# Scores and attention outputs in groups of two chunks, on a new layout of the eight PSUM banks

## The chip, the cores and the metric

The kernel runs on one NeuronCore of a Trainium2 chip. The metric is the time of one execution on the device, in microseconds (us). Engines are named as in the profile: PE is TensorE's matmul side and PEld its weight loads, DVE is VectorE, ACT is ScalarE, POOL is GpSimd, SP is SyncE with its DMA queue.

## What is computed

64 graphs of 128 nodes with 512 features go through two layers. Cut to what matters:

```python
h = relu(layernorm(x))                       # x: (64, 128, 512)
alpha = relu((h @ wq) @ (h @ wk).T) * (adj != 0)
x = x + softmax(alpha, axis=1) @ (h @ weight)
h = relu(layernorm(x))
q, k, v = h @ Wq + bq, h @ Wk + bk, h @ Wv + bv          # 16 heads of 32
scores = where(adj == 0, -inf, q @ k.T / sqrt(32))
x = x + (softmax(scores, axis=-1) @ v) @ Wo + bo
```

## The kernel before

Graphs are taken two at a time (a pair), so there are 32 pairs; a step of the main loop works on pair g in the attention layer and, interleaved with it, on pair n = g + 1 in the graph layer. Features are cut into four chunks c of 128, and a chunk holds four heads of 32 features. Chunk c of graph b is unit u = 2c + b: one unit is the four heads' scores of one graph, 128 x 512 numbers. There are 8 units in a pair and four buffers (SLOTS) for them.

The big products are split in two parts, high and low, so that each is three matmuls per chunk: `by_columns` (12 matmuls with 256 moving columns, both graphs at once; L655 to L657) makes t = h (wq wk^T), q and k, transposed; `by_rows` (12 matmuls with 512 columns, one graph; L643 to L645) makes hw, v and the output projection o. The matrix m = wq wk^T is formed once at the start. In fp32 without a split, and so in two passes each, run: the scores (`scores`, L756), 8 matmuls per chunk, each on the 32 rows of the array that hold its head's features and each writing another of the banks `head` 0 to 3; the products of probabilities and v (`probs_v`, L774), 8 per chunk, each on 32 columns of the array; alpha (L695) and alpha times hw (L717). Transposes of the probabilities (`transpose_probs`, L765), four per unit, of x (L667) and of the edges (L700) use an identity.

Around a unit the chain is: scores on PE; mask and scale into `probs` (DVE, L524); row maximum (DVE, L527); exponential, four heads (ACT, L353); reciprocal and product, "normalise" (DVE, L533, L535); transpose (PE, L765); copy to `probsT` (ACT, L359); product with v (PE, L774). The result of a chunk is split by `att_hi` (ACT, L364) and `att_lo` (DVE, L541). It then goes into `project_o`, and `residual1` (DVE, L549) adds it to xs, which is stored. In the graph layer `copy_t` (L314), `mask_alpha` (L488 to L497), `scale_hw` (L328) and `residual0` (L508) play these parts. `place_qk` (L344, L346) moves q and k out of PSUM with their biases, `copy_v` (L339) v.

PSUM has eight banks. Four are `head`: scores of a chunk use all four, then two of them take the transposed probabilities and a third the attention output. So a chunk's scores wait until the chunk before has left them (waits in `scores`). The other four, p, q, r, s, go round among all projections.

The order of the work is written out by hand, once per engine, in that engine's `step`; engines meet through semaphores only, and each engine does its list strictly in order. `over_pairs` runs steps 0 and 29 to 31 apart and the rest in a loop of two. `more` is false in the last step, `more2` in the last two.

## Time and profile before

| | us |
|---|---|
| three runs, median (lowest to highest) | 1687.48 (1684.92 to 1695.24) |
| the profiled execution | 1682.51 |
| its span, first to last instruction | 1680.7 |
| PE busy | 1632.3, 97% |
| DVE busy | 1072.4, 64% |
| ACT busy | 921.1, 55% |
| POOL busy | 122.0, 7% |

The durations of PE overlap: a matmul is shown from its start to a modelled end, and the next one starts before that. What a matmul costs the stream is therefore the distance of two starts, which is read from the timeline. A group of 8 fp32 matmuls appears as 16, one for each pass.

### The profile page before, as it was taken

The page shows a single profiled execution, that of the slowest core. Times are in us where ns is not written, and L with a number is a line of the kernel's source. Part 1 is how long each engine was busy: PE and PEld are TensorE (multiplying, and loading weights), DVE is VectorE, ACT ScalarE, POOL GpSimd, SP SyncE. Part 2 cuts the span into 40 slices and gives each one's busy share as a digit, 9 for nine tenths or more (in the row PEclk, how much of TensorE's full clock was granted, in tenths as well). Part 3 has the DMA queues.
Part 4 walks back from the last instruction along what each step waited for, and adds up shares of the span by engine and source line. Part 5 has one row for each costly group of instructions (what it writes and reads, how often), then busy time and mean ns, then how long its engine had stood idle before and what let it go on. Part 6 is the DMA issues. An engine that isn't in the chain of part 4 may idle for free.

```text
span 1680.7 us, 35404 instructions
## 1 busy us (share of the span) xinstructions
PE 1632.3 (97%) x13312; PEld 1354.0 (81%) x13312; DVE 1072.4 (64%) x2185; ACT 921.1 (55%) x3154; POOL 122.0 (7%) x103
## 2 busy tenths in 40 slices
PE   7899999999999999999999999999999999999996
PEld 4788888888888888888888888888888888888884
DVE  4566666666666766666766666766666766666753
ACT  4355655655655655655655655655655555655553
POOL 0000000000000000000000000000000000000000
PEclk9999999999999999999999999999999999999997
DMA  5000000000000000000000000000000000000000
GB/s 200 17 26 19 28 17 27 28 25 16 28 16 27 28 25 16 28 16 28 28 25 16 28 16 28 28 25 16 28 16 28 28 25 16 28 16 29 26 14 13
DMA packets 31565, 45.77 MB, mean 27 GB/s; under 512 B 3248, under 2 KB 11440, under 8 KB 31536
## 3 DMA queue, kind: packets, MB, share of 16 engines
q1 hardware_dynamic: 29808, 45.10, 7.8%
q10 hardware_dynamic: 1728, 0.27, 0.1%
q8 instruction: 20, 0.33, 0.1%
q14 instruction: 9, 0.07, 0.0%
HBM read 28.58 MB, written 16.78 MB: 27 GB/s over the span
## 4 chain that ended last, share of the span: by engine, by line
PE 74%; DVE 11%; ACT 10%; issue 3%; DMA 1%; DVEq 0%; POOL 0%; ACTq 0%
ACT probs L353 9%; PE head L765 7%; PE head L774 4%; PE p L655 4%; PE q L643 4%; PE head L756 4%; PE s L695 4%; PE p L657 4%; PE p L656 4%; PE q L645 4%; PE q L644 4%; DVE probs L535 3%; DVE nmax L527 3%; DVE probs L524 3%; PE q L655 2%
## 5 line engine op out<-in xcount | busy, mean ns | idle before, releaser
L353 ACT ACTIVATE probs<-probs,nmax 128x128 f32<-128x128 f32 x1024 | 397.0, 391 | 265.3 <-DVE nmax L527 265.3
L524 DVE SCALAR_TENSOR_TENSOR probs<-head,mask_add 128x512 f32<-128x512 f32 x256 | 174.8, 683 | 46.0 <-PE head L756 44.8
L541 DVE SCALAR_TENSOR_TENSOR attT_lo<-head,bv,attT_hi 128x256 fp32r<-128x256 f32 x128 | 61.8, 483 | 212.2 <-ACT attT_hi L364 212.1
L353 ACT ACTIVATION_READ_ACCUMULATOR probs<-probs,nmax 128x1 f32 x1024 | 193.6, 189 | 0.0
L765 PEld LDWEIGHTS head<-ident,probs 128*128 128x128 f32 x1024 | 116.0, 141 | 94.1 <-DVE probs L535 47.6
L765 PE MATMUL head<-ident,probs 128*128 128x128 f32 x1024 | 160.5, 280 | 23.6 <-DVE probs L535 20.4
L535 DVE TENSOR_TENSOR probs<-probs,rsums 128x512 f32<-128x512 f32 x256 | 177.2, 692 | 8.8
L527 DVE TENSOR_REDUCE nmax<-probs 128x4 f32<-128x512 f32 x256 | 175.7, 686 | 8.8
L359 ACT ACTIVATE probsT<-head 128x512 f32<-128x512 f32 x256 | 148.1, 593 | 39.7 <-PE head L765 39.4
L533 DVE RECIPROCAL rsums<-sums 128x4 f32<-128x4 f32 x256 | 45.6, 178 | 191.0 <-ACT probs L353 191.0
L260 POOL TENSOR_TENSOR rstd<-var_eps,minus_half 128x2 f32<-128x2 f32 x64 | 44.6, 696 | 1459.7 <-DVE var_eps L447 1459.7
L364 ACT ACTIVATE attT_hi<-head,bv 128x256 fp32r<-128x256 f32 x128 | 60.9, 476 | 117.1 <-PE head L774 117.1
L655 PE MATMUL p<-hT_hi,wq_hi 128*128 128x256 f32 x384 | 118.2, 308 | 1.1 <-DVE hT_lo L513 1.1
L655 PE MATMUL p<-hT_hi,wk_hi 128*128 128x256 f32 x384 | 112.0, 292 | 0.0
L657 PE MATMUL p<-hT_hi,wq_lo 128*128 128x256 f32 x384 | 108.5, 283 | 0.0
L656 PE MATMUL p<-hT_lo,wk_hi 128*128 128x256 f32 x384 | 108.4, 282 | 0.0
L656 PE MATMUL p<-hT_lo,wq_hi 128*128 128x256 f32 x384 | 108.2, 282 | 0.0
L657 PE MATMUL p<-hT_hi,wk_lo 128*128 128x256 f32 x384 | 108.2, 282 | 0.0
L344 ACT ACTIVATE qT<-p,bq 128x256 f32<-128x256 f32 x96 | 45.0, 468 | 95.8 <-PE p L657 95.8
L756 PEld LDWEIGHTS head<-kT,qT 32*128 32x128 f32 x2048 | 69.1, 186 | 34.5 <-issue 30.2
L756 PE MATMUL head<-kT,qT 32*128 32x128 f32 x2048 | 93.5, 297 | 1.2 <-DVE attT_lo L541 1.2
L774 PE MATMUL head<-probsT,v 128*32 128x128 f32 x2048 | 83.3, 281 | 1.4 <-ACT probsT L359 1.4
(166 smaller groups left out, 4264.0 us busy)
## 6 DMA issues: line engine op xcount, KB each, us to landing
x_in_sb<-in_x SPq DMA_DIRECT2D x32, 512.0 KB, 3.4
out_x<-xs SPq DMA_DIRECT2D x32, 512.0 KB, 2.8
adj_sb<-in_adj SPq DMA_DIRECT2D x32, 128.0 KB, 2.1
probs<-in_L_gnn_wq SPq DMA_DIRECT2D x1, 1024.0 KB, 5.9
probsT<-in_L_gnn_wk SPq DMA_DIRECT2D x1, 1024.0 KB, 8.5
probs<-in_L_gnn_weight SPq DMA_DIRECT2D x1, 1024.0 KB, 5.5
probsT<-in_L_gnn_Wq SPq DMA_DIRECT2D x1, 1024.0 KB, 6.4
probs<-in_L_gnn_Wk SPq DMA_DIRECT2D x1, 1024.0 KB, 5.0
```

Source lines behind the costliest of these rows:

```text
L353: last = nc.scalar.activation(probs[:, s, j], probs[:, s, j], ACT.Exp, bias=nmax[:, s, j:j + 1], accum_out=sums[:, s, j:j + 1])
L359: nc.scalar.activation(probsT[:, u % SLOTS].rearrange("p h q -> p (h q)"), head_bank[:, u % PAIR], ACT.Copy).then_inc(probsT_ready, 1)
L524: nc.vector.scalar_tensor_tensor(probs[:, s], head_bank[:, :, b * P:(b + 1) * P], SCALE, mask_b, ALU.mult, ALU.add).then_inc(score_masked, 1)
L527: nc.vector.tensor_reduce(nmax[:, s], probs[:, s], AXIS.X, ALU.max, negate=True).then_inc(max_ready, 1)
L535: nc.vector.tensor_tensor(probs[:, s], probs[:, s], rsums[:, s].rearrange("p (h a) -> p h a", a=1).to_broadcast([P, HC, P]), ALU.mult).the ...
L643: nc.tensor.matmul(bank_out[:], hi[:, c, b], weight_hi[:, c], start=(c == 0), stop=False)
L655: nc.tensor.matmul(region, weight_hi[:, c, cols], h_hi, start=(c == 0), stop=False)
L656: nc.tensor.matmul(region, weight_hi[:, c, cols], h_lo, start=False, stop=False)
L657: last = nc.tensor.matmul(region, weight_lo[:, c, cols], h_hi, start=False, stop=(c == C - 1))
L756: last = nc.tensor.matmul(head_bank[:, j, chunk(b)], qT[rows, c % 2, b], kT[rows, c % 2, b], start=True, stop=True)
L765: last = nc.tensor.transpose(head_bank[:, u % PAIR, chunk(j)], probs[:, u % SLOTS, j], ident[:])
L774: last = nc.tensor.matmul(head_bank[DH * j:DH * (j + 1), PV, chunk(b)], v[:, b, head * DH:(head + 1) * DH], probsT[:, (c * PAIR + b) % SLO ...
```

## The change

Two chunks are now one half of a pair. `scores` takes a half: 16 matmuls (32 passes) that fill the four banks 0 to 3 completely, twice per pair in place of four groups of 8. `probs_v` likewise takes a half, writes to a bank of its own (4 or 5), and `att_hi` and `att_lo` follow once per half, each with two instructions under one wait and one signal. qT and kT keep all four chunks in place of two. The masking and the row maximum of a unit, until now one after the other, are separate entries in DVE's list.

The second half of a pair's outputs, its o projection, its last addition and its store move into the next step (`prev` is true where there is one), where they lie between the next pair's scores and its transposes. In turn q and k of chunks 0 to 2 and the x0 transpose and the split of h of the next but one pair are done at the end of a step, and v within it. The parts of `project_v`, `project_hw` and `project_o`, which were cut in pieces to fill gaps, are whole. All eight banks are laid out anew, with other waits before each reuse; the layer norms' statistics have two buffers; on SP the store goes ahead of the load of x, and on POOL the inverse root ahead of the addition of bo. The lists of all engines are new. ACT's list in a step now begins with `copy_t`, `att_hi` of the pair before and the first exponentials; the rest of ACT's and DVE's lists follows the same pattern and is described where the prediction needs it. The diff is cut to its core.

```diff
-        head_bank = ctx.enter_context(nc.psum_tensor("head", [P, HC, D], F32))
-        PV = 2
-        def bank(name):
-            return ctx.enter_context(nc.psum_tensor(name, [P, D], F32))
-        p_bank, q_bank, r_bank, s_bank = bank("p"), bank("q"), bank("r"), bank("s")
-        x0_bank, t_bank, x1_bank = [q_bank, r_bank], [q_bank, r_bank], [p_bank, q_bank]
-        hw_bank, v_bank, o_bank = [q_bank, p_bank], [q_bank, s_bank], [r_bank, s_bank]
-        qk_bank = [p_bank, p_bank, p_bank, s_bank]
-        m_bank = [p_bank, s_bank]
+        banks = ctx.enter_context(nc.psum_tensor("banks", [P, 8, D], F32))
+        tr_bank = [7, 7, 4, 7, 0, 3, 6, 7]
+        qk_bank = [1, 3, 6, 7]
+        pv_bank = [4, 5]
+        x0_bank, x1_bank, t_bank = [1, 2], [1, 2], [7, 6]
+        hw_bank, v_bank, o_bank = [5, 6], [5, 4], [5, 6]
+        edge_bank, alpha_bank = 4, 6
+        m_bank = [0, 3]
...
                 if more2:
                     load_adj(g + 2)
+                if prev:
+                    store(g - 1, 1 - parity)
+                if more2:
                     load_x(g + 2)
-                store(g, parity)
             over_pairs(sp, step)
+            store(pairs - 1, (pairs - 1) % 2)
             sp.wait_ge(stored, 16 * pairs)
...
-            def att_hi(g, c):
-                wait(act, pv_done, g, C, c + 1)
-                nc.scalar.activation(attT_hi[:, c].rearrange("p b n -> p (b n)"), head_bank[:, PV, 0:PAIR * P],
-                                     ACT.Identity, bias=bv[:, c:c + 1]).then_inc(att_hi_ready, 1)
+            def att_hi(g, half):
+                wait(act, pv_done, g, 2, half + 1)
+                for c in (2 * half, 2 * half + 1):
+                    cols = slice(c % 2 * PAIR * P, (c % 2 + 1) * PAIR * P)
+                    last = nc.scalar.activation(attT_hi[:, c].rearrange("p b n -> p (b n)"),
+                                                banks[:, pv_bank[half], cols], ACT.Identity, bias=bv[:, c:c + 1])
...
-            def step(g, parity, more, more2):
+            place_qk(0, 1)
+            relu_h0(1)
+            place_qk(0, 2)
+            def step(g, parity, prev, more, more2):
                 n = g + 1
+                if more:
+                    copy_t(n, 0)
+                if prev:
+                    att_hi(g - 1, 1)
                 exp_scores(g, 0)
-                place_qk(g, 1)
+                if more:
+                    copy_t(n, 1)
                 exp_scores(g, 1)
-                if more:
-                    relu_h0(n)
+                place_qk(g, 3)
+                exp_scores(g, 2)
+                copy_probsT(g, 0)
+                exp_scores(g, 3)
+                if more:
+                    exp_alpha(n)
+                copy_probsT(g, 1)
...
-                s, c, b = u % SLOTS, u // PAIR, u % PAIR
-                wait(dve, score_done, g, C, c + 1)
+                s, i = u % SLOTS, u % SLOTS
+                b = u % PAIR
+                wait(dve, score_done, g, 2, u // SLOTS + 1)
                 wait(dve, tr_done, g, UNITS, u + 1 - SLOTS)
                 mask_b = mask_add[:, parity, b:b + 1].to_broadcast([P, HC, P])
-                nc.vector.scalar_tensor_tensor(probs[:, s], head_bank[:, :, b * P:(b + 1) * P],
+                nc.vector.scalar_tensor_tensor(probs[:, s], banks[:, 0:HC, i * P:(i + 1) * P],
                                                SCALE, mask_b, ALU.mult, ALU.add).then_inc(score_masked, 1)
+            def row_max(g, u):
+                s = u % SLOTS
                 wait(dve, score_masked, g, UNITS, u + 1)
                 nc.vector.tensor_reduce(nmax[:, s], probs[:, s], AXIS.X, ALU.max,
                                         negate=True).then_inc(max_ready, 1)
...
-            def step(g, parity, more, more2):
+            def step(g, parity, prev, more, more2):
                 n = g + 1
                 mask_scores(g, parity, 0)
                 mask_scores(g, parity, 1)
-                normalise(g, 0)
-                normalise(g, 1)
-                if more:
-                    split_h0(n)
+                row_max(g, 0)
+                row_max(g, 1)
+                if prev:
+                    att_lo(g - 1, 1)
+                if more:
                     masks(n, 1 - parity)
-                att_lo(g, 0)
                 mask_scores(g, parity, 2)
                 mask_scores(g, parity, 3)
-                normalise(g, 2)
-                normalise(g, 3)
-                att_lo(g, 1)
+                row_max(g, 2)
+                normalise(g, 0)
+                row_max(g, 3)
+                normalise(g, 1)
...
+            def project_v(g, b, more):
+                if b == 0 and more:
+                    wait(pe, x1_ready, g, 2, 3)
+                elif b == 0:
+                    wait(pe, y_ready, g, 2, -1)
+                else:
+                    wait(pe, probsT_ready, g, UNITS, 3)
+                by_rows(banks[:, v_bank[b]], hT1_hi, hT1_lo, b, v_hi, v_lo).then_inc(v_done, 1)
...
+            def scores(g, half, more):
+                wait(pe, qk_ready, g, 4, 2 * half + 2)
+                if half == 0:
+                    wait(pe, probsT_ready, g, UNITS, -3)
+                    if more:
+                        wait(pe, hT0_ready, g, 2, 4)
+                else:
+                    wait(pe, score_masked, g, UNITS, SLOTS)
+                for i in range(2):
+                    c = 2 * half + i
+                    for b in range(PAIR):
+                        for j in range(HC):
+                            rows = slice(DH * j, DH * j + DH)
+                            last = nc.tensor.matmul(banks[:, j, chunk(i * PAIR + b)], qT[rows, c, b], kT[rows, c, b],
+                                                    start=True, stop=True)
+                last.then_inc(score_done, 1)
...
-            def scores(g, c):
-                wait(pe, qk_ready, g, 4, c + 1)
-                wait(pe, score_masked, g, UNITS, c * PAIR)
-                wait(pe, probsT_ready, g, UNITS, c * PAIR)
-                wait(pe, att_split, g, C, c)
-                for b in range(PAIR):
-                    for j in range(HC):
-                        rows = slice(DH * j, DH * j + DH)
-                        last = nc.tensor.matmul(head_bank[:, j, chunk(b)], qT[rows, c % 2, b], kT[rows, c % 2, b],
-                                                start=True, stop=True)
-                last.then_inc(score_done, 1)
...
-            def probs_v(g, c):
-                wait(pe, probsT_ready, g, UNITS, c * PAIR + PAIR)
+            def probs_v(g, half):
+                wait(pe, probsT_ready, g, UNITS, half * SLOTS + SLOTS)
                 wait(pe, v_ready, g, 2, 2)
-                for b in range(PAIR):
-                    for j in range(HC):
-                        head = c * HC + j
-                        last = nc.tensor.matmul(head_bank[DH * j:DH * (j + 1), PV, chunk(b)],
-                                                v[:, b, head * DH:(head + 1) * DH],
-                                                probsT[:, (c * PAIR + b) % SLOTS, j], start=True, stop=True)
+                for i in range(2):
+                    for b in range(PAIR):
+                        for j in range(HC):
+                            head = (2 * half + i) * HC + j
+                            last = nc.tensor.matmul(banks[DH * j:DH * (j + 1), pv_bank[half], chunk(i * PAIR + b)],
+                                                    v[:, b, head * DH:(head + 1) * DH],
+                                                    probsT[:, i * PAIR + b, j], start=True, stop=True)
                 last.then_inc(pv_done, 1)
...
+            def project_o(g, b, next_alpha):
+                wait(pe, att_split, g, 2, 2)
+                if b == 1 and next_alpha:
+                    wait(pe, alpha_masked, g, 1, 3)
+                elif b == 1:
+                    wait(pe, qk_ready, g, 4, min(7, 4 * (pairs - g)))
+                by_rows(banks[:, o_bank[b]], attT_hi, attT_lo, b, o_hi, o_lo).then_inc(o_done, 1)
...
-            project_q(0, 0)
-            project_k(0, 0)
-            project_v(0, 0, 0, C)
-            def step(g, parity, more, more2):
+            for c in (0, 1):
+                project_q(0, c)
+                project_k(0, c)
+            transpose_x0(1)
+            project_q(0, 2)
+            project_k(0, 2)
+            def step(g, parity, prev, more, more2):
                 n = g + 1
-                scores(g, 0)
-                project_q(g, 1)
-                project_k(g, 1)
-                if more:
-                    transpose_x0(n)
-                project_v(g, 1, 0, 2)
-                transpose_probs(g, 0)
-                project_v(g, 1, 2, C)
-                transpose_probs(g, 1)
-                project_q(g, 2)
-                probs_v(g, 0)
-                project_k(g, 2)
-                scores(g, 1)
+                scores(g, 0, more)
+                if prev:
+                    probs_v(g - 1, 1)
                 if more:
                     project_t(n, 0)
                     project_t(n, 1)
-                    project_t(n, 2)
-                transpose_probs(g, 2)
-                if more:
-                    project_t(n, 3)
-                transpose_probs(g, 3)
-                if more:
-                    project_hw(n, 0, 0, 2)
-                probs_v(g, 1)
+                    wait(pe, tT_ready, n, 2, 1)
+                project_q(g, 3)
+                project_k(g, 3)
+                if prev:
+                    project_o(g - 1, 0, more)
                 if more:
                     alpha_product(n)
-                scores(g, 2)
-                if more:
-                    project_hw(n, 0, 2, C)
-                    project_hw(n, 1, 0, C)
-                    wait(pe, alpha_masked, n, 1, 1)
-                project_q(g, 3)
-                if more:
+                transpose_probs(g, 0, more)
+                scores(g, 1, more)
+                transpose_probs(g, 1, more)
+                if prev:
+                    project_o(g - 1, 1, more)
+                if more:
+                    project_hw(n, 0)
+                transpose_probs(g, 2, more)
+                if more:
+                    project_hw(n, 1)
                     alpha_hw(n, 0)
-                transpose_probs(g, 4)
+                transpose_probs(g, 3, more)
                 if more:
                     alpha_hw(n, 1)
-                transpose_probs(g, 5)
-                project_k(g, 3)
-                probs_v(g, 2)
-                project_o(g, 0, 0, 2, more)
-                scores(g, 3)
-                project_o(g, 1, 0, 2, more)
+                project_v(g, 0, more)
+                project_v(g, 1, more)
                 if more:
                     transpose_x1(n)
-                project_o(g, 0, 2, 3, more)
-                project_o(g, 1, 2, 3, more)
-                transpose_probs(g, 6)
+                transpose_probs(g, 4, more)
+                probs_v(g, 0)
+                transpose_probs(g, 5, more)
+                transpose_probs(g, 6, more)
                 if more:
                     project_q(n, 0)
                     project_k(n, 0)
-                transpose_probs(g, 7)
-                if more:
-                    project_v(n, 0, 0, 2)
-                probs_v(g, 3)
-                if more:
-                    project_v(n, 0, 2, C)
-                project_o(g, 0, 3, C, more)
-                project_o(g, 1, 3, C, more)
+                    project_q(n, 1)
+                    project_k(n, 1)
+                if more2:
+                    transpose_x0(n + 1)
+                transpose_probs(g, 7, more)
+                if more:
+                    project_q(n, 2)
+                    project_k(n, 2)
             over_pairs(pe, step)
+            probs_v(pairs - 1, 1)
+            project_o(pairs - 1, 0, False)
+            project_o(pairs - 1, 1, False)
```

On PE before, in the middle of a step of the loop (head is the scores' bank, r and s are banks): one chunk's attention outputs, the alpha product and edge transposes, then the third chunk's scores, 8 matmuls.

```order
L774 MATMUL head<-probsT,v 32x128 x8
L695 MATMUL s<-tT,hT 128x128 x8
L700 MATMUL r<-ident,edge 128x128 x2
L187 REGISTER_ALU
L756 MATMUL head<-kT,qT 128x128 x8
```

On PE now, at the beginning of a step in the loop (banks is all of PSUM): the first half's scores, directly followed by the second half's outputs of the pair before, then t.

```order
L810 MATMUL banks<-kT,qT 128x128 x16
L188 ISA x2
L849 MATMUL banks<-probsT,v 32x128 x16
L188 REGISTER_ALU
L188 ISA
L691 MATMUL banks<-hT_hi,m_hi 128x256
```

And on PE now, in the middle of the step, from the alpha product to the transposes of units 0 and 1, with the second half's scores between them.

```order
L735 MATMUL banks<-tT,hT 128x128 x8
L188 REGISTER_ALU
L742 MATMUL banks<-ident,edge 128x128 x2
L188 REGISTER_ALU x2
L838 MATMUL banks<-ident,probs 128x128 x4
L188 REGISTER_ALU
L810 MATMUL banks<-kT,qT 128x128 x16
L188 REGISTER_ALU
L838 MATMUL banks<-ident,probs 128x128 x4
```

The scores stood in groups of 8 with other work on either side, and stand in groups of 16, once next to a group of outputs.

On DVE before, at the beginning of a step: units 0 and 1 are masked, reduced and normalised before anything else.

```order
L524 SCALAR_TENSOR_TENSOR probs<-head,mask_add 128x512
L187 REGISTER_ALU
L527 TENSOR_REDUCE nmax<-probs 128x4
L187 REGISTER_ALU
L524 SCALAR_TENSOR_TENSOR probs<-head,mask_add 128x512
L187 REGISTER_ALU
L527 TENSOR_REDUCE nmax<-probs 128x4
L533 RECIPROCAL rsums<-sums 128x4
L535 TENSOR_TENSOR probs<-probs,rsums 128x512
```

And on DVE now: the low parts of the last pair's attention and the masks of the next graphs come ahead of the first normalisation.

```order
L540 SCALAR_TENSOR_TENSOR probs<-banks,mask_add 128x512
L188 REGISTER_ALU
L540 SCALAR_TENSOR_TENSOR probs<-banks,mask_add 128x512
L188 REGISTER_ALU
L546 TENSOR_REDUCE nmax<-probs 128x4
L188 REGISTER_ALU
L546 TENSOR_REDUCE nmax<-probs 128x4
L188 ISA
L562 SCALAR_TENSOR_TENSOR attT_lo<-banks,bv,attT_hi 128x256 x2
L188 ISA
L479 TENSOR_SCALAR edge<-adj_sb 128x256
```

The two low parts moved ahead of unit 0's normalisation, which follows only after the masks of units 2 and 3.

## Rows read from the trace of the kernel before

**Rows 1.** The page: busy time of PE, and its granted clock in 40 slices.
```profile
PE 1632.3 (97%) x13312; PEld 1354.0 (81%) x13312; DVE 1072.4 (64%) x2185; ACT 921.1 (55%) x3154; POOL 122.0 (7%) x103
...
PEclk9999999999999999999999999999999999999997
```

**Rows 2.** Windows: set-up, first pair, two middle pairs, last pair.
```profile
core 0: us, PE busy (x) PEld busy (x) DVE busy (x) ACT busy (x) POOL busy (x), PEclk, DMA share, GB/s
0.00:65.50 65.50, 48.38 (x214) 33.53 (x214) 29.25 (x46) 23.90 (x32) 5.20 (x11) 0.92 0.41 137
65.50:115.50 50.00, 49.71 (x415) 41.81 (x414) 31.47 (x65) 28.85 (x99) 3.79 (x3) 1.00 0.05 14
872.30:922.70 50.40, 49.94 (x415) 41.73 (x414) 32.97 (x69) 28.23 (x98) 3.79 (x3) 1.00 0.07 23
922.70:973.20 50.50, 50.01 (x415) 41.69 (x414) 33.14 (x69) 28.19 (x98) 3.79 (x3) 1.00 0.06 23
1629.00:1681.00 52.00, 35.07 (x269) 27.27 (x268) 21.72 (x40) 22.26 (x83) 0.00 (x0) 0.76 0.06 21
```

**Rows 3.** PE's waits: us in total, times, longest.
```profile
PE head L765 <- DVE probs L535: 20.4, 40, 4.2
```

**Rows 4.** Timeline of PE, 905 to 910: start, us, instruction.
```profile
905.24 0.27 PE L656 MATMUL s<-hT_lo,wk_hi 128*128 128x256 f32 x1
...
906.43 0.28 PE L657 MATMUL s<-hT_hi,wk_lo 128*128 128x256 f32 x1
906.64 0.65 PE L774 MATMUL head<-probsT,v 128*32 128x128 f32 x16
907.21 0.51 PE L643 MATMUL r<-wo_hi,attT_hi 128*128 128x512 f32 x1
907.55 0.40 PE L644 MATMUL r<-wo_lo,attT_hi 128*128 128x512 f32 x1
...
908.48 0.40 PE L645 MATMUL r<-wo_hi,attT_lo 128*128 128x512 f32 x1
908.81 0.73 PE L756 MATMUL head<-kT,qT 32*128 32x128 f32 x16
909.47 0.50 PE L643 MATMUL s<-wo_hi,attT_hi 128*128 128x512 f32 x1
909.80 0.39 PE L644 MATMUL s<-wo_lo,attT_hi 128*128 128x512 f32 x1
```

**Rows 5.** Timeline of PE at 909.20, 909.32 and 909.44: passes then running.
```profile
909.02 0.40 PE L756 MATMUL head<-kT,qT 32*128 32x128 f32 x8
...
909.13 0.40 PE L756 MATMUL head<-kT,qT 32*128 32x128 f32 x8
...
909.25 0.29 PE L756 MATMUL head<-kT,qT 32*128 32x128 f32 x4
```

**Rows 6.** Timeline of PE around the transposes of three units.
```profile
879.81 0.40 PE L645 MATMUL s<-wv_hi,hT_lo 128*128 128x512 f32 x1
...
880.92 0.28 PE L656 MATMUL p<-hT_lo,wq_hi 128*128 128x256 f32 x1
...
913.01 0.40 PE L645 MATMUL s<-wo_hi,attT_lo 128*128 128x512 f32 x1
...
914.51 0.28 PE L656 MATMUL p<-hT_lo,wq_hi 128*128 128x256 f32 x1
...
917.25 0.60 PE L765 MATMUL head<-ident,probs 128*128 128x128 f32 x4
```

**Rows 7.** Groups by line: count, busy us, mean ns of one, idle before.
```profile
L353 ACT ACTIVATE probs<-probs,nmax 128x128 f32<-128x128 f32 x1024 | 397.0, 391 | 265.3 <-DVE nmax L527 265.3
L524 DVE SCALAR_TENSOR_TENSOR probs<-head,mask_add 128x512 f32<-128x512 f32 x256 | 174.8, 683 | 46.0 <-PE head L756 44.8
L359 ACT ACTIVATE probsT<-head 128x512 f32<-128x512 f32 x256 | 148.1, 593 | 39.7 <-PE head L765 39.4
L508 DVE TENSOR_TENSOR xs<-x_in_sb,q 128x512 f32<-128x512 f32 x32 | 21.8, 681 | 4.0 <-PE q L717 4.0
```

297 lines of the change are left out of this document (157 added, 140 removed).

## The prediction

> **What bounds the kernel now.** I read the page first: TensorE (PE) is busy for 97% of the span at full clock, VectorE (DVE) 64%, ScalarE (ACT) 55% [rows 1]. A kernel like this gets faster only if PE's own stream gets shorter. Then the windows: a middle pair of graphs takes 50.40 us and the next 50.50, mean 50.45, and of each all but half a microsecond is counted busy; in front stand 65.5 us of set-up, the first pair takes 50.0, and the last 51.7 us of the 1680.7 are one pair with idle gaps at a mean clock of 0.76 [rows 2]. So 65.5 + 50.0 + 30 x 50.45 + 51.7 = 1680.7. The list of waits shows one that matters on PE, for the normalised probabilities before a transpose, 20.4 us [rows 3]. Most of the gain has to hide inside "busy", so I read starts, not durations, in the timeline.
>
> There the regular spacing of PE is 0.119 us for a 256-column matmul (905.24 to 906.43 is ten steps) and 0.232 for a 512-column one (907.55 to 908.48 is four) [rows 4]. A scores group (8 matmuls of four 32-row strips, shown as 16 passes) breaks it. The matmul before it starts at 908.48, the second one after it at 909.80: 1.32 us, less two regular steps of 0.232, is 0.86 for the group. Inside, the passes run in waves of four that start at 908.81, 909.02, 909.13 and 909.25 [rows 4, 5]: a wave costs 0.112 when the group is running, 4 waves 0.45. The other 0.41 is entry and exit: 0.10 more before it, 0.10 on the first wave, 0.11 behind the last, 0.10 on the matmul after next. The attention-output group (8 matmuls on 32-column strips) reads the same way: 906.43 to 907.55 is 1.12, less 0.119 and 0.232, is 0.77; the rest beyond 4 waves of 0.11 is 0.33.
>
> The Trainium skill, TensorEngine Tiling (Array Packing), section Tiling Modes, says that a change of tiling mode, not of tile, drains the engine. The trace agrees: the extra 0.41 and 0.33 us stand at the group's two ends and none of it between waves.
>
> **The change part by part.** Times are per pair of graphs.
>
> Grouping. Four scores groups become two of 16 matmuls, and four attention-output groups become two. No matmul is removed. Two scores groups cost 2 x 0.86 today and one double one 0.86 + 0.45 = 1.31: 0.41 saved, twice, is 0.81 (unrounded). For the outputs 2 x 0.77 against 0.77 + 0.44: 0.33 saved, twice, is 0.67. Together 1.48 us.
>
> Adjacency. The first scores group now stands directly before the previous pair's second output group. One exit and one entry fall together. At most one entry and one "matmul after next" go (0.20), at least nothing, since the array still goes from row strips to column strips; I take 0.10, the middle.
>
> The transposes that wait. Two of the eight probability transposes stop PE today. The second unit's: 879.81 to 880.92 is 1.11, against 0.23 + 4 x 0.11 + 0.12 = 0.79 with nothing waited for (the four at 917.25, unwaited, take 0.60: three steps of 0.11 and one duration of 0.27): 0.32 lost. The seventh's: 913.01 to 914.51 is 1.50, so 0.71 lost [rows 6]. Sum 1.03, and 0.1 is scattered. In the changed order there is far more PE work between a score and its transpose. To see whether the stalls go, and no others come, I laid the new PE order out from the step's start with the prices above: scores 1.3; outputs of the last pair to 2.5; t to 8.2; q3, k3 to 11.0; o0 to 13.8; alpha and edge to 15.8; transpose 0 to 16.3; second scores 17.6; transpose 1 to 18.0; o1 to 20.8; hw0 to 23.6; transpose 2 to 24.0; hw1 26.8; then alpha x hw and transpose 3 to 29.0; v0 31.8; v1 34.5; x1 transposes 35.4; transpose 4, outputs, transposes 5 and 6 to 38.0; q0 k0 q1 k1 to 43.6; x0 44.5; transpose 7 to 44.9; q2 k2 to 47.8.
>
> Against that I put ACT and DVE in their new orders, with about 1.55 us for the exponentials of one unit (four of 0.39 that follow one another closely), 0.7 for a masked score, a row maximum or a normalisation, and 0.6 for a bank copied [rows 7]. ACT's first work in a step is now the copy of t, and it can't start before t's first half is done at 5.6. Behind it stand the high part of the last pair's attention (to 6.9) and the first exponentials (6.9 to 8.4). DVE, which has done two masks and two maxima by 3.9, waits for that high part until 6.9: about 3 us of new idle time on DVE. Behind it: low part 7.8, next graph's masks 9.4, two more score masks 10.6, normalisation 0 at 12.0. PE wants it at 15.8, so 3.8 us are left. Normalisation 1 ends 13.5 and is wanted at 17.6. Normalisation 6 ends 35.2, wanted at 37.5; 7 ends 41.8, wanted at 44.5. Both stalls go: 1.03 saved, nothing late next.
>
> The tight places of the new order are three. v0 reuses the bank that the first graph-layer residual reads: that graph's alpha x hw starts at 26.8, ends 27.9, the addition (0.68) ends 28.6, and v0 is due at 29.0: 0.35 left. The outputs at 35.85 need v1 copied: v1's last pass ends 34.8, the copy 0.60, so 35.4: 0.4 left. o1 needs alpha masked: done 17.0, due 18.0. If one of these is late by 0.5 it costs 0.5 per pair, 15 us in all.
>
> Moved edits off PE. The store of a pair goes behind the next step's work and ahead of the load of x on SyncE's queue; the load waits longer anyway (for the second residual, 29.9, against the output's last addition at 22). xs is written again by the second residual at 27.9, some 6 us after the store is issued. The split of h moves to the end of DVE's step, done at 47.5, wanted at 50.3. Double buffers for layer-norm statistics add no instruction. DVE and ACT keep their instruction counts but for ACT's and DVE's high and low parts, which were four waits and are two. GpSimd's inverse root is no longer behind the bias addition. I cost all of it at nothing: DVE is busy for 33 of 50 us, ACT for 28 [rows 2].
>
> **The sum.** Per pair 50.45 - 1.48 - 0.10 - 1.03 = 47.84. Ahead of the loop PE now also does q1, k1, q2, k2 (48 x 0.119 = 5.7) and an x0 transpose (0.9) but not v0 (2.8): 65.5 + 3.8 = 69.3. The first step has no outputs and no o of a pair before: 47.84 - 1.2 - 5.6 + 0.1 = 41.1. Then 29 x 47.84 = 1387.4, and one step without x0 transposes, 47.0. The last step, laid out the same way, reaches its last outputs at 25.2, waits 2.0 for their high and low parts, and does the two o: 24 x 0.232 = 5.6 at full clock, or nearer 10 at the lower clock of the end (the last window's mean is 0.76 [rows 2]), then an addition and the store. That is 37 to 41; I take 38.5, against 51.7 today. Span: 69.3 + 41.1 + 1387.4 + 47.0 + 38.5 = 1583.3. The profiled execution took 1682.5 for a span of 1680.7, so 1585.1 for one like it; the median of the runs shown, 1687.5, is 1.003 times the profiled one, which makes 1590.
>
> **Rivals.**
> A new wait. One of the three tight places, or the late start of ACT and DVE in each step, is missed by 1 to 1.5 us. For it: 0.35 us is less than my placing is good for. Against it: the next ones have over 1 us. 31 x 1.25 = 39 more: 1629.
> The added half of a group gains little. If the 0.41 and 0.33 go with each eight matmuls and not with the entry, grouping saves nothing: 31 x 1.58 = 49 more, 1639. Against it: the waves inside a group are spaced 0.11 with no sign of a repeating cost. The Trainium skill, TensorE: Matmul & The Clock Gate, section "Wait — 56ns, not 53.3ns?", gives some 62 ns per MATMUL for the sequencer where the engine decodes in software; the 16 added passes of a group would then take 0.99 us in place of 0.45, which by that page would make an estimated 1657. The trace has 16 passes in 0.46 us, below 30 ns each, but perhaps out of a filled queue.
> Slower. Beyond the first eight, matmuls of a group don't run four abreast, since the queue has run dry. Unpacked, a 128-column pass costs 0.11 (as a transpose's), two per matmul, so eight added ones 1.75 in place of 0.45: +1.3 in each of four groups, 5.2 per pair, and 31 x 5.2 = 161 more: 1751. It decides from 0.65 us per group on, where all 2.61 saved are used up. Nothing in the group of today shows it.
> The change doesn't do what it says: the order on PE has 16 scores in a row, so that is excluded.
>
> **Chances.** Forecast 0.73; a new wait 0.13; grouping gains little 0.08; slower 0.03; others 0.03. A measurement tells 1%, 17 us, from no change. Faster by over 1% (below 1670) is the first three and a part of the others: 0.94; within 1%: 0.03; slower: 0.03. The forecast's own spread is the tail (3 us either way), the adjacency (3) and my reading of spacings (0.2 per pair, 6): 1576 to 1604. To leave out no more than 2 in 10 with the new wait in it, I reach from 1572 to 1630.
>
> **What would show it.** Right: a middle pair of 47.8 us; a scores group of 32 passes with its waves still 0.11 apart; no wait for probabilities in PE's list in the middle of the run; DVE waiting 3 us per pair for the high part of attention. Wrong: a wave gap of 0.2 in mid group, a matmul line of v or a transpose with idle time before it in each pair, or a middle pair above 49.

## The result, and the profile after

The changed kernel takes 1569.63 us (median of 4 runs, 1569.4 to 1572.15), the kernel before 1686.2 us on the same chip: ratio 0.9305, 95% interval 0.9274 to 0.9336. It is faster, by 117 us. The prediction was 1590 us with a range from 1572 to 1630: the sign was right, the time lies 2.4 us below the range. The profiled execution took 1572.15 us for a span of 1570.4.

First the page after: busy times of the engines, the clock of PE in 40 slices, and the queue of instructions.

```profile
PE 1547.0 (99%) x13312; PEld 1361.9 (87%) x13312; DVE 1088.6 (69%) x2185; ACT 905.7 (58%) x3154; POOL 120.7 (8%) x103
...
PEclk9999999999999999999999999999999999999999
...
q8 instruction: 20, 0.33, 0.1%
```

PE has the same 13312 passes as before [rows 1] and 85 us less busy time: what went is mostly the spacing between their starts, which "busy" counts. Now the windows, the same stretches as [rows 2] and the last but one step.

```profile
core 0: us, PE busy (x) PEld busy (x) DVE busy (x) ACT busy (x) POOL busy (x), PEclk, DMA share, GB/s
0.00:67.20 67.20, 51.01 (x255) 37.98 (x255) 32.97 (x48) 25.95 (x36) 5.16 (x11) 0.95 0.39 133
67.20:108.20 41.00, 41.00 (x363) 36.80 (x362) 31.24 (x64) 26.94 (x96) 3.75 (x3) 1.00 0.06 18
868.20:915.70 47.50, 47.50 (x419) 42.10 (x418) 33.56 (x69) 27.73 (x98) 3.75 (x3) 1.00 0.07 25
915.70:963.20 47.50, 47.50 (x419) 42.09 (x418) 33.56 (x69) 27.74 (x98) 3.75 (x3) 1.00 0.07 25
1485.72:1532.30 46.58, 46.58 (x411) 41.06 (x410) 29.67 (x61) 26.77 (x96) 3.09 (x2) 1.00 0.04 13
1532.30:1570.40 38.10, 30.89 (x289) 25.15 (x288) 21.32 (x42) 21.77 (x84) 0.00 (x0) 0.94 0.08 28
```

A middle pair takes 47.50 us in place of 50.45, the first 41.0 in place of 50.0, the tail 38.1 in place of 51.7, the set-up 67.2 in place of 65.5. The span fell by 110.3 us: 85.5 in 29 middle pairs, 9.0 in the first step, 13.6 in the tail and 3.9 in the step ahead of it, less 1.7 given back in the set-up. Part of the tail's gain is clock: its mean is 0.94 where it was 0.76.

The waits after: PE's for probabilities, and DVE's longest.

```profile
PE banks L838 <- DVE probs L554: 0.3, 1, 0.3
...
DVE attT_lo L562 <- ACT attT_hi L375: 92.7, 33, 6.7
```

The 20.4 us of [rows 3] are 0.3. DVE waits 2.8 us per pair for the high part of attention (3 was predicted), and in the middle of the run PE waits for neither it nor ACT.

The timeline of PE where the pair begins: scores of a half, outputs, t.

```profile
867.97 0.28 PE L693 MATMUL banks<-hT_hi,wk_lo 128*128 128x256 f32 x1
868.18 1.17 PE L810 MATMUL banks<-kT,qT 32*128 32x128 f32 x32
869.28 1.08 PE L849 MATMUL banks<-probsT,v 128*32 128x128 f32 x32
870.29 0.38 PE L691 MATMUL banks<-hT_hi,m_hi 128*128 128x256 f32 x1
870.51 0.28 PE L692 MATMUL banks<-hT_lo,m_hi 128*128 128x256 f32 x1
```

And the same timeline at 868.30, 868.66 and 869.02: passes then running.

```profile
868.18 0.39 PE L810 MATMUL banks<-kT,qT 32*128 32x128 f32 x4
...
868.39 0.51 PE L810 MATMUL banks<-kT,qT 32*128 32x128 f32 x12
...
868.84 0.40 PE L810 MATMUL banks<-kT,qT 32*128 32x128 f32 x8
```

From 868.39 to 868.84 are four waves of 0.112, as in the short group [rows 4, 5]: the eight added matmuls run four abreast. The two groups together, 867.97 to 870.51, take 2.54, less 0.119 and 0.119 of regular steps: 2.30. By the prediction's own prices it is 1.31 + 1.21 - 0.10 = 2.42. So by this row the neighbours share 0.22 and not 0.10, if each group by itself costs what the prediction put.

### The profile page after: what moved, and what is told of

Same layout as the page of the kernel before. It is cut to its first block, busy times and chain, and to the rows that moved or that the text cites. A ratio compares the mean times of both kernels' runs of the same rounds, so it can differ in the third digit from the quotient of the medians.

```text
span 1570.4 us, 35339 instructions
## 1 busy us (share of the span) xinstructions
PE 1547.0 (99%) x13312; PEld 1361.9 (87%) x13312; DVE 1088.6 (69%) x2185; ACT 905.7 (58%) x3154; POOL 120.7 (8%) x103
## 4 chain that ended last, share of the span: by engine, by line
PE 98%; DMA 1%; DVE 1%; ACT 0%; issue 0%; POOL 0%; ACTq 0%; DVEq 0%
PE banks L691 12%; PE banks L693 12%; PE banks L692 12%; PE banks L680 11%; PE banks L681 11%; PE banks L679 11%; PE banks L838 8%; PE banks L810 4%; PE banks L849 4%; PE banks L735 4%; PE banks L703 4%; PE banks L756 3%; PE banks L882 0%; PE banks L742 0%; PE banks L872 0%; DMA probs<-in_L_gnn_wq 0%
## 5 line engine op out<-in xcount | busy, mean ns | idle before, releaser
L540 DVE SCALAR_TENSOR_TENSOR probs<-banks,mask_add 128x512 f32<-128x512 f32 x256 | 170.1, 685 | 91.5 <-PE banks L838 56.0
L368 ACT ACTIVATE probsT<-banks 128x512 f32<-128x512 f32 x256 | 144.7, 592 | 86.8 <-PE banks L838 84.8
L838 PE MATMUL banks<-ident,probs 128*128 128x128 f32 x1024 | 151.9, 276 | 0.3 <-DVE probs L554 0.3
L691 PE MATMUL banks<-hT_hi,wq_hi 128*128 128x256 f32 x512 | 150.4, 294 | 1.3 <-DVE hT_lo L528 1.3
L691 PE MATMUL banks<-hT_hi,m_hi 128*128 128x256 f32 x512 | 146.6, 286 | 1.4 <-DVE m_lo L582 1.4
L693 PE MATMUL banks<-hT_hi,wq_lo 128*128 128x256 f32 x512 | 145.0, 283 | 0.0
L692 PE MATMUL banks<-hT_lo,wq_hi 128*128 128x256 f32 x512 | 144.8, 283 | 0.0
L691 PE MATMUL banks<-hT_hi,wk_hi 128*128 128x256 f32 x512 | 144.8, 283 | 0.0
L693 PE MATMUL banks<-hT_hi,wk_lo 128*128 128x256 f32 x512 | 144.8, 283 | 0.0
L692 PE MATMUL banks<-hT_lo,wk_hi 128*128 128x256 f32 x512 | 144.7, 283 | 0.0
```

The costliest lines, as they stand in the source:

```text
L368: nc.scalar.activation(probsT[:, u % SLOTS].rearrange("p h q -> p (h q)"), banks[:, tr_bank[u]], ACT.Copy).then_inc(probsT_ready, 1)
L540: nc.vector.scalar_tensor_tensor(probs[:, s], banks[:, 0:HC, i * P:(i + 1) * P], SCALE, mask_b, ALU.mult, ALU.add).then_inc(score_masked, 1)
L691: nc.tensor.matmul(region, weight_hi[:, c, cols], h_hi, start=(c == 0), stop=False)
L692: nc.tensor.matmul(region, weight_hi[:, c, cols], h_lo, start=False, stop=False)
L693: last = nc.tensor.matmul(region, weight_lo[:, c, cols], h_hi, start=False, stop=(c == C - 1))
L838: last = nc.tensor.transpose(banks[:, tr_bank[u], chunk(j)], probs[:, u % SLOTS, j], ident[:])
```

## Experiments

"A pair" is the distance between the alpha products of two successive pairs in the middle of the run. All kernels compute the whole reference. e8 and e12 alter the kernel before, all others the changed one. The times of e11 are those of one execution.

| run | median us (range) | ratio to before (95%) | a pair, us |
|---|---|---|---|
| e1_split_s1 | 1589.82 (1586.6 to 1591.2) | 0.9419 (0.9382 to 0.9457) | 48.03 |
| e2_split_v0 | 1574.74 (1573.4 to 1580.2) | 0.9342 (0.9302 to 0.9383) | 47.61 |
| e3_apart | 1578.45 (1578.1 to 1579.1) | 0.9358 (0.9323 to 0.9393) | 47.77 |
| e4_groups_of_8 | 1621.8 (1621.4 to 1622.6) | 0.9616 (0.958 to 0.9652) | 49.10 |
| e5_pool_back | 1571.98 (1571.6 to 1576.4) | 0.9333 (0.9269 to 0.9397) | 47.50 |
| e6_merged_pool | 1677.98 (1675.6 to 1685.6) | 0.996 (0.9925 to 0.9995) | 48.4 and 54 to 56 |
| e7_max_beside | 1571.09 (1570.0 to 1573.3) | 0.9326 (0.9262 to 0.939) | 47.50 |
| e8_b_t1_later | 1680.79 (1673.6 to 1692.8) | 0.9973 (0.9935 to 1.0011) | 50.29 |
| e9_merged_moved | 1598.96 (1596.5 to 1601.1) | 0.9484 (0.9456 to 0.9511) | 48.33 |
| e10_merged_spread | 1661.6 (1660.5 to 1662.4) | 0.9858 (0.9832 to 0.9884) | 50.8, six of them 49.2 |
| e11_loop_moved | 1662.01 (one run) | | 47.5 and 53 to 55 |
| e12_before_moved | 1711.55 (1709.2 to 1717.1) | 1.0192 (1.0166 to 1.0218) | 50.4 and 52 to 54 |

**e1: the second half's scores in two groups.**

```diff
-                transpose_probs(g, 0, more)
-                scores(g, 1, more)
+                scores_chunk(1, 0)
+                transpose_probs(g, 0, more)
+                scores_chunk(1, 1).then_inc(score_done, 1)
```

> The changed kernel with one edit: the second half's 16 score matmuls stand as 8 and 8, with the transposes of unit 0 between them. Theory G (entering and leaving a group of strips costs time, whatever its length): one more group end per pair, 0.41 us less about 0.05 that a transpose as neighbour spares, so 0.36 us per pair, a middle pair of 47.86 us and 11.5 us in all, 1581. Rival W (the gain came from waits that went, the grouping itself gives nothing): 47.5 us per pair, 1570.

The pair grew by 0.53, more than expected. Two timelines of PE show where. The changed kernel, from the alpha product to o:

```profile
834.09 1.95 PE L735 MATMUL banks<-tT,hT 128*128 128x128 f32 x16
835.88 0.38 PE L742 MATMUL banks<-ident,edge 128*128 128x128 f32 x2
836.09 0.60 PE L838 MATMUL banks<-ident,probs 128*128 128x128 f32 x4
836.62 1.17 PE L810 MATMUL banks<-kT,qT 32*128 32x128 f32 x32
837.73 0.66 PE L838 MATMUL banks<-ident,probs 128*128 128x128 f32 x4
838.14 0.48 PE L679 MATMUL banks<-wo_hi,attT_hi 128*128 128x512 f32 x1
```

e1, the same stretch:

```profile
844.75 1.95 PE L735 MATMUL banks<-tT,hT 128*128 128x128 f32 x16
846.54 0.38 PE L742 MATMUL banks<-ident,edge 128*128 128x128 f32 x2
846.85 0.73 PE L815 MATMUL banks<-kT,qT 32*128 32x128 f32 x16
847.51 0.66 PE L843 MATMUL banks<-ident,probs 128*128 128x128 f32 x4
848.09 0.73 PE L815 MATMUL banks<-kT,qT 32*128 32x128 f32 x16
848.94 0.63 PE L843 MATMUL banks<-ident,probs 128*128 128x128 f32 x4
849.33 0.48 PE L679 MATMUL banks<-wo_hi,attT_hi 128*128 128x512 f32 x1
```

From the alpha product to o it is 4.05 against 4.58. The first group of 16 passes takes 0.66 to the next start, the second 0.85. The 0.19 between them is a wait: unit 1's transposes write the bank out of which ACT still copies unit 0's, and they now start 1.43 us after those and not 1.64. The other 0.34 is the price of one more group.

**e2: the first half's outputs in two groups**, with unit 5's transposes between them (the same edit, on `probs_v`).

> The changed kernel with one edit: the first half's 16 attention-output matmuls stand as 8 and 8, with the transposes of unit 5 between them. Theory G: 0.33 less 0.05 is 0.28 us per pair, a middle pair of 47.78, 9 us in all, 1579. Rival W: no change, 1570.

Where it was edited, from the start of the outputs to q0, it is 2.147 us against 1.861, +0.286, as expected; the whole pair grew by only 0.11. The rest comes back behind it: the 256-column matmuls of q and k of chunks 0 and 1 are spaced 0.117 us where they are 0.120 in the changed kernel. Why, stays open.

**e3: the two groups that stand next to each other, apart.**

```diff
                 scores(g, 0, more)
+                if more:
+                    project_t(n, 0)
                 if prev:
                     probs_v(g - 1, 1)
                 if more:
-                    project_t(n, 0)
                     project_t(n, 1)
```

> The changed kernel with one edit: the first half of t (24 matmuls) stands between the scores and the last pair's outputs, which are neighbours in the changed kernel. If neighbours of two tilings share one exit and one entry, 0.20 us per pair, 47.7 and 1576. If, as the prediction took it, 0.10: 47.6 and 1573. If the array pays both in full between row strips and column strips: no change.

+0.27 per pair, 0.24 of it where the edit stands and the rest in the spacing of q3 and k3 behind it. Standing together is worth the 0.20 that was its upper bound, and a little more.

**e4: all four groups of 32 passes cut into 16 and 16**, e1's and e2's edit in all places and work between all parts; this undoes grouping and adjacency, and leaves the order and the banks.

> The changed kernel with all four groups of 16 cut into 8 and 8, with other work between (parts of t in the first half's scores and the last pair's outputs, transposes in the other two); the waits of the order stay covered. Theory G: 0.41 + 0.36 + 0.28 + 0.33 and 0.20 for the neighbours that are lost is 1.58 us per pair, a middle pair of 49.1, 49 us in all, 1619; so half of the gain of the change is given back and the other half is not grouping. Rival W: at most 5 us, 1575.

49.10 us a pair, 1.60 more; 1621.8 us. The sum is as expected (1.58), its parts less so: e1's wait of 0.19 is in it, and as much comes back in the spacing of q and k, as in e2. With e3's 0.24 to 0.27 for the adjacency, some 1.35 are left for the grouping. Together they are worth 1.6 us a pair and some 50 us of the 117.

**e5: GpSimd's addition of bo back ahead of the inverse root.**

```diff
                 if more:
                     inverse_root(g + 1, 1)
+                    add_bo(g + 1, 1 - parity)
                 if more2:
                     inverse_root(g + 2, 0)
-                if more:
-                    add_bo(g + 1, 1 - parity)
```

> The changed kernel with GpSimd's list in the old order: the addition of bo ahead of the inverse root of the next but one pair. In the changed kernel a layer-norm application of VectorE (0.54 us) takes 2.6 us where it starts beside that addition (2.4 us). If the two hold each other up, it is back at 0.54 in each pair, and VectorE has 2 us more to spare; TensorE does not wait for it either way, so the pair stays at 47.5 and the time at 1570. Rival: the 2 us are on the path (the x0 transposes start 0.7 us after them), and the pair gets shorter.

No difference in time, and one in the trace, which the last section shows.

**e7: the row maxima of units 0 to 2 directly behind their masks on DVE**, as before the change.

> The changed kernel with the row maxima of units 0 to 2 directly behind their masks again on VectorE. The prediction costed VectorE's new list at nothing: 47.5 us per pair, 1570. Rival: VectorE's list is tight enough for this to move TensorE: more than 0.1 us per pair.

No difference: DVE has 14 us of idle time in a pair.

**e8: the kernel before, with unit 1's transposes 0.7 us later**, in the middle of q2.

> The kernel before with one edit: unit 1's transposes, for which TensorE waits in every pair, stand after the first half of q's second chunk and not ahead of it. If the wait read from the starts is a real one of 0.32 us per pair, 0.2 to 0.3 of it go (the outputs behind it then wait up to 0.15 for the copy): a middle pair of 50.2, 1678. Rival: the spacing there is no wait but a cost of the transposes, and nothing changes: 50.45, 1686.

Its undisturbed pairs take 50.29, so 0.16 of the 0.32 that this stall cost came off. Three of them took 56 us, though, and the time of the whole didn't fall. What happened there only e6 made plain.

**e6: the outputs of both halves in one group of 64 passes** (8 buffers for probsT; `probs_v(g - 1, 0)` stands directly ahead of `probs_v(g - 1, 1)`), with e5's edit.

> The changed kernel with both halves' attention outputs of a pair in one group of 32 matmuls, behind the next pair's first scores, with eight buffers for the transposed probabilities in place of four, and GpSimd's order as in the run before. Theory G: the group between transposes of the changed kernel costs 1.16 us and its 32 passes cost 8 waves of 0.112, 0.89, inside a longer group: 0.27 less per pair, a middle pair of 47.23, 8.4 us in all, 1561. Rival: taking 1.2 us out from between the x1 transposes and q0 uncovers a wait for the low part of h: no gain or a loss, 1570 or more.

A clear miss, with two causes. PE's waits in e6, and from its page the instruction queue:

```profile
PE banks L808 <- issue: 38.3, 18, 2.6
PE banks L836 <- DVE probs L551: 22.1, 63, 1.8
...
q8 instruction: 137, 2.24, 0.6%
```

The second row is a new wait: without outputs between them the transposes of units 5 and 6 are ahead of their normalisations, and even a good pair takes 48.4. The first is the larger: in every second pair, where PE's loop of two pairs jumps back, the jump took 3.3 to 3.9 us in the trace (0.21 in the changed kernel), and PE stood still at the scores behind it. The instruction queue moved 137 packets and 2.24 MB, where it had been 20 and 0.33. Behind each of these 13 stops the granted clock also fell to half (1.2 GHz) for 3.4 or 6.8 us.

**e9: e6 with its loop moved.** 16 matmuls that nobody uses stand ahead of the set-up.

```diff
             pe.wait_ge(ident_ready, 1)
+            for i in range(16):
+                nc.tensor.matmul(banks[:, m_bank[0], chunk(i % C)], ident[:], ident[:], start=True, stop=True)
```

> The kernel of the run e6 with 16 more matmuls (of the identity with itself, into a bank whose content is overwritten later) ahead of the set-up, which put the loop of TensorE back to the place in the program that it has in the changed kernel. Theory A, the long jumps back (3.3 to 3.9 us in place of 0.2, with some 9 more packets on the instruction queue) come from where the loop stands in the program: no long jump, every pair 48.4 us, and 67.2 + 40.2 + 29 x 48.4 + 47.5 + 39 = 1597.5 us of span, some 1600. Theory B, they come from what the loop contains: 1676 to 1680, as e6.

1598.96 us: theory A, to 2 us. No jump is over 0.25 us, 79 us came off by adding work, and `PE banks L836 <- DVE probs L551` still stands at 22.2 us, 0.7 per pair. The pair is 0.83 longer than in the changed kernel, though one group of outputs less had been expected to save 0.27; the other 0.4 of this loss has no row.

**e11: the changed kernel with its loop moved**, the same edit with 48.

> The changed kernel with 48 more such matmuls ahead of the set-up and nothing else; they take at most 48 x 0.22 = 10.6 us, in a stretch where TensorE is partly idle. If long jumps depend on the loop's place, and if what counts is its place within pieces of the program of 16 KB (the size of one packet of the instruction queue; e6's loop stood 64 instructions of the hardware earlier, this one stands 192 later, which is the same place within such a piece): long jumps, every second pair 53 us or more, 1650 us or so. If they don't, or if other pieces count: 1570 to 1583, pairs of 47.5.

All 13 jumps back took 3.3 to 3.8 us, and every second pair 53 to 55. The instruction queue moved 138 packets and 2.26 MB. The timeline of PE at one of the jumps, which began at 916.89:

```profile
918.79 0.28 PE L693 MATMUL banks<-hT_hi,wk_lo 128*128 128x256 f32 x1
920.56 0.73 PE L810 MATMUL banks<-kT,qT 32*128 32x128 f32 x16 [1.49 <-ACT kT L352]
923.35 1.24 PE L810 MATMUL banks<-kT,qT 32*128 32x128 f32 x16 [2.06 <-issue]
924.51 1.94 PE L849 MATMUL banks<-probsT,v 128*32 128x128 f32 x32
```

The sequencer runs some 2 us ahead of the array, so the first 2 us of the jump are covered; then PE has nothing to do for 1.5, gets 16 passes, and waits 2.1 more in the middle of the group. "ACT kT" is only the last signal that the profile saw before: in the changed kernel the scores start 0.21 behind the same matmul, at 868.18. The last row, 1.94 for outputs that take 1.08 in the changed kernel, shows a second loss: the clock. Windows of e11, a pair without a jump and this one:

```profile
core 0: us, PE busy (x) PEld busy (x) DVE busy (x) ACT busy (x) POOL busy (x), PEclk, DMA share, GB/s
837.41:884.91 47.50, 47.50 (x415) 42.09 (x414) 33.57 (x68) 27.77 (x98) 3.75 (x3) 1.00 0.08 26
884.91:937.83 52.92, 49.37 (x415) 43.42 (x414) 33.57 (x68) 27.76 (x98) 3.75 (x3) 0.97 0.07 24
```

Once PE had stood idle, the granted clock was at half (1.2 GHz) for 3.4 us; so it was at all 13 jumps, for 3.4 or 6.8 us, 75 us in all. Of the 83 us that the long pairs cost, 49 are PE's idle time at the scores, and the clock is enough for the rest.

**e12: the kernel before with its loop moved**, by 16 matmuls.

> The kernel before with 16 more matmuls ahead of the set-up, so its loop stands 64 instructions of the hardware later. Its own runs spread from 1678 to 1707 us so far, although the profiled one has no long jump; the kernel of e8, whose loop stands at the same place, had three long jumps of 4.8 to 5.2 us in one execution and runs from 1674 to 1693. Theory A: the place of before's loop is at an edge, where a jump is long now and then; moved, it is off that edge: runs within 3 us of each other at about 1678, or, if it was moved onto the bad side, a long jump at every turn and 1680 + 14 x 5 = 1750. Theory B: the spread of before has another cause: the same spread as before's own runs in this call, and a median within 3 us.

All 13 jumps took 3.3 to 3.9 us: 1711.55 against 1680.19 us for the kernel before beside it. It landed on the bad side, so theory A holds in its second form; a long jump costs its pair 2.5 us here and not the 5 expected, 32 us in all. The granted clock fell behind only four of the 13: those pairs take 54.1 us, the others 52.3.

**e10: e9 with the transposes of units 5 and 6 behind q0 and k0.**

```diff
                 transpose_probs(g, 4, more)
-                transpose_probs(g, 5, more)
-                transpose_probs(g, 6, more)
                 if more:
                     project_q(n, 0)
+                transpose_probs(g, 5, more)
+                if more:
                     project_k(n, 0)
+                transpose_probs(g, 6, more)
```

> As e9, and the transposes of units 5 and 6 stand behind q0 and k0 of the next pair, 1.4 and 2.9 us later, so that the normalisations they waited for in e6 (0.35 us each, 22.1 us in all) are done. Theory: with the waits gone the pair takes 47.50 - 0.33 (one group of outputs less) + 0.10 (two more places where transposes meet other work) = 47.3 us, so 1570 - 31 x 0.2 = 1564 us with no long jumps. Rival 1: the waits stay or move on to later transposes: 48.4 and 1600. Rival 2: long jumps as in e6: 1640 to 1680.

PE's waits in e10:

```profile
PE banks L689 <- DVE hT_lo L525: 60.3, 32, 1.9
...
PE banks L836 <- DVE probs L551: 1.8, 1, 1.8
```

The waits for probabilities are gone and a larger one is there: q0 now comes too soon behind the transposes of x1, and waits for the split of h. In the changed kernel the first half's outputs and the transposes of units 5 and 6, 1.9 us together, cover that split. But the wait is only half of the loss. Windows of two successive pairs:

```profile
core 0: us, PE busy (x) PEld busy (x) DVE busy (x) ACT busy (x) POOL busy (x), PEclk, DMA share, GB/s
981.55:1030.77 49.22, 47.30 (x415) 42.03 (x414) 33.54 (x69) 27.87 (x98) 3.78 (x3) 1.00 0.07 24
1030.77:1081.68 50.91, 48.99 (x415) 43.74 (x414) 33.51 (x69) 27.87 (x98) 3.78 (x3) 0.97 0.07 23
```

At full clock the pair is the expected 47.3 and the wait of 1.9. In all but six of the middle pairs the granted clock fell to 1.2 GHz for 3.4 us right behind the wait, which costs 1.6 more. So one group of outputs less can't be had without other work in this place, and none of the versions tried beats the changed kernel.

## Why the prediction came out as it did

**Bound by PE's stream:** right. PE is 98% of the chain that ended last.

**Grouping, 1.48 us:** the mechanism is right. The waves inside are 0.112 apart, and e4 undid it, with the adjacency, for 1.60 (expected 1.58); by itself it is nearer 1.35. The rivals "gains little" and "slower" are excluded. One reading was inexact: of the 0.41 us, 0.10 stand between the first wave and the second, here as in before (868.18 to 868.39), and so not all at the two ends. 32 passes of scores take 1.10 us to the next group's start, 34 ns each with the entry. The Trainium skill, TensorE: Matmul & The Clock Gate, section "Wait — 56ns, not 53.3ns?", has some 62 ns per MATMUL where the sequencer decodes in software; the trace doesn't show that price in a group of twice the length either.

**The stalls at transposes, 1.03 us:** the waits are gone, 20.4 us of them against 0.3; that this was worth 1.03 per pair was not measured by itself. That no new wait came (the rival at 1629) was nearer than it seems: e1, e6 and e10 each make one with a move of 0.2 to 2 us.

**Adjacency, 0.10 us:** mis-sized. I took the middle between 0 and 0.20; the row shows 0.22, above the upper bound, and e3 gives 0.27 for taking it away. There was a reason to choose the upper end: some 0.1 us is added on entering and on leaving a group [rows 4], and between neighbours one entry and one exit don't exist, whatever the strips. By itself it is 3 to 5 us of the miss, but the grouping gives as much back: e4 takes both away for 1.60, where the prediction had 1.58.

**The rest of the pair, at nothing:** this is the largest term that failed. The pair is 0.34 us shorter than 47.84. By e4, grouping and adjacency explain 0.02 of that; the other 0.32 is in terms that I had put at nothing. I had named 0.1 of scattered stall and left it in the sum without a reason, and I gave no price to making the cut projections whole or to the new neighbours of every group. One such neighbour can be seen, the groups between transposes. The timeline of PE around the first half's outputs:

```profile
903.16 0.60 PE L838 MATMUL banks<-ident,probs 128*128 128x128 f32 x4
903.69 1.08 PE L849 MATMUL banks<-probsT,v 128*32 128x128 f32 x32
904.70 1.09 PE L838 MATMUL banks<-ident,probs 128*128 128x128 f32 x8
905.55 0.36 PE L691 MATMUL banks<-hT_hi,wq_hi 128*128 128x256 f32 x1
```

From 903.16 to 904.70 are four transposes, 0.44, and the outputs, which cost 1.10 and not 1.21; half of the difference is lost again in the transposes behind them. No run isolates these terms, and what makes up the 0.32 stays open. The whole, 0.34 x 29, is 9.9 us.

**Set-up:** 67.2 against 69.3, 2.1 us too long. It varies by itself: the first alpha product starts at 38.1 to 42.8 us in kernels that are alike up to there.

**First step, last steps:** 41.0 against 41.1, 46.6 against 47.0, 38.1 against 38.5. Right.

**From span to median:** I multiplied by 1.003, since the median of before was above its profiled execution. After the change the median is 0.998 of it: the profiled execution had a mean granted clock of 0.996, the three others 0.998. These 7.4 us are nearly as large a part of the miss as the pair, and this step failed too; one execution against the median of a few tells nothing about another kernel.

Together 12.9 us of span and 7.4 of this factor make the miss of 20.4 us. The range's low end, 1572, was too near. The adjacency and the scattered 0.1, which I had named, take 6 us off 1585 at their ends. The factor and the set-up had no spread in the prediction: put at its inverse the factor takes 5 more, and the set-up varies by 2 to 4. That is 1570 to 1572, with nothing left for a spacing read wrongly.

**Edits off PE at nothing:** right in time for the two that were tested, by e5 and e7; the store's move and the double buffers were not. Not quite free, however: the first normalisation of x takes 2 us longer, below, and its reader is PE.

## What to carry to other kernels

On PE, count changes between full and partial tilings: here each cost some 0.2 us, so groups that use strips belong together, and next to each other, as here row strips ahead of column strips. Before merging further, look which work the group covers by standing where it does: in e10 a wait of 1.9 us cost 3.5, as the granted clock fell behind it. When a kernel with a loop gets slower by a few per cent with no wait to name, look at the first instructions behind the jump and at the packets of the instruction queue, and move the loop by some instructions before judging the edit.

## What the hardware showed that I had not expected

**The place of a loop in the program.** Three pairs of kernels differ in nothing but matmuls ahead of the set-up: e6 and e9, the changed kernel and e11, the kernel before and e12. In one of each pair every jump of PE takes 0.21 us, in the other 3.3 to 3.9. By the pairs with a long jump less the others it costs 32 us (e12), 80 (e6) and 83 (e11), the falls of the clock behind it included, and needs no change in the loop. In e8 three of 13 jumps took 4.8 to 5.2 us, at the place where the kernel before has its loop; the runs of before from 1678 to 1707 us, with granted clocks from 0.994 down to 0.982, look like the same, but no long jump of before was in a trace. Each of e11's jumps fetches (138 - 20) / 13 = 9.1 packets more, of 16.4 KB each. Both profiled executions of the result have none, so the 110.3 us between their spans are not owed to it; whether some of the last 6 us of the 117 are, in the runs of before, stays open.

The Trainium skill, Runtime: NRT & Kernel Launch, section Instruction fetch mechanics, says that instructions come in blocks of 16 KiB, that TensorE's store holds 2048 instructions, and that a taken jump whose target isn't in the window held at that time stops until it has been fetched. The trace agrees in the size of the packets, 16.4 KB, and in the stop. By that page a loop of two pairs, 2 x (419 + 418) matmuls and weight loads and what isn't shown, is an estimated seven blocks of 256 instructions or a bit more, of the eight that the store would hold, and spans one block more or less by its place. That this is what tips the store over is argued and was not tested; nor was a place 256 instructions further.

**GpSimd holds VectorE up.** The first normalisation of x per pair takes 2.6 us and not 0.54. The timelines of POOL and DVE in the changed kernel:

```profile
906.93 0.69 POOL L264 TENSOR_TENSOR rstd<-var_eps,minus_half 128x2 f32<-128x2 f32 x1 [6.78 <-DVE var_eps L461]
907.58 2.40 POOL L270 TENSOR_TENSOR xs<-xs,bo 128x1024 f32<-128x1024 f32 x1
907.66 3.07 DVE L467 TENSOR_SCALAR xn<-x_in_sb,mean_var,rstd 128x512 f32<-128x512 f32 x2 [0.80 <-POOL rstd L264]
```

And in e5, where the addition came first in GpSimd's list:

```profile
912.38 0.70 POOL L264 TENSOR_TENSOR rstd<-var_eps,minus_half 128x2 f32<-128x2 f32 x1 [4.44 <-DVE var_eps L460]
...
913.11 1.00 DVE L466 TENSOR_SCALAR xn<-x_in_sb,mean_var,rstd 128x512 f32<-128x512 f32 x2 [0.81 <-POOL rstd L264]
```

Two normalisations take 1.00 alone and 3.07 beside the addition, which started 0.08 before them: the first, 2.61, ends 0.3 us behind the addition. The Trainium skill, SBUF — State Buffer, section Who interferes with whom, says that VectorE in its two-port fast modes and GpSimd take one pair of ports by an exclusive lock, and that the one that starts first keeps it. The trace agrees. It costs nothing here, as x0's transposes start at 911.39, 0.7 us behind the second normalisation's end; this was a fourth tight place, which the prediction didn't see.
